# Last stage of a graph network: seven block products in another order, weight sums moved, a residual buffer for every tile

**Trace summary.** How to read it: one execution, slowest core, us unless ns; L and a number is a source line. 1 busy time by engine, 2 the same in 40 slices (tenths; PEclk the granted TensorE clock), 3 DMA queues, 4 the chain that set the end, 5 groups by cost and what they waited for, 6 DMA issues and landing times.

```text
span 1211.1 us, 14330 instructions
## 1 busy us (share of the span) xinstructions
PE 984.6 (81%) x4630; PEld 787.0 (65%) x4630; DVE 751.2 (62%) x1764; ACT 445.1 (37%) x848; POOL 206.7 (17%) x318
## 2 busy tenths in 40 slices
PE   4798998898899878998899986999986999642340
PEld 2566798797888656776677774777764777532230
DVE  7887844656698668944588633478744788332232
ACT  5667631534447723421333322334301334110111
POOL 3010017415423122101121001021002110000000
PEclk9699999999999899998899998899998999866765
DMA  5447756921248454347342366132486230323232
GB/s 179 78 91 207 212 122 161 207 59 35 89 148 290 164 172 146 96 146 245 119 139 70 116 174 217 35 123 86 121 250 232 91 101 32 112 75 101 78 89 68
DMA packets 61011, 159.79 MB, mean 132 GB/s; under 512 B 19379, under 2 KB 20388, under 8 KB 60734
## 3 DMA queue, kind: packets, MB, share of 16 engines
q1 hardware_dynamic: 33342, 72.17, 20.7%
q0 software_dynamic: 17248, 66.66, 19.2%
q10 hardware_dynamic: 10336, 19.85, 4.9%
HBM read 128.37 MB, written 50.78 MB: 148 GB/s over the span
## 4 chain that ended last, share of the span: by engine, by line
PE 49%; DVE 17%; DMA 16%; ACT 7%; issue 6%; POOL 1%; ACTq 1%; SPq 0%; DVEq 0%; POOLq 0%
PE bank L2038 27%; PE bank L2054 6%; PE bank L1119 5%; DMA res<-y_dram 4%; DMA out<-o 4%; DMA t_dram<-w_piece 4%; PE bank L1151 4%; DMA w_piece<-w_neigh 4%; PE bank L665 3%; PE bank L629 2%; DVE hot_keys L446 1%; ACT squares L1346 1%; DVE hot_src L445 1%; DVE f_st L85 1%; DVE h_stage L1842 1%
## 5 line engine op out<-in xcount | busy, mean ns | idle before, releaser
L2038 PE MATMUL bank<-w_slot,h_stage 128*125 128x512 f32 x1680 | 403.2, 401 | 23.8 <-DVE h_stage L1842 20.4
L2038 PEld LDWEIGHTS bank<-w_slot,h_stage 128*125 128x125 f32 x1680 | 316.0, 189 | 109.2 <-DVE h_stage L1842 26.2
L2054 PE MATMUL bank<-g_rows,a_stage 125*125 125x512 f32 x800 | 217.1, 433 | 110.2 <-DVE o L1984 54.6
L2054 PEld LDWEIGHTS bank<-g_rows,a_stage 125*125 125x125 f32 x800 | 164.0, 208 | 161.0 <-issue 119.9
L1753 ACT ACTIVATE w_slot<-w_piece 128x512 fp32r<-128x512 f32 x104 | 65.0, 625 | 211.4 <-DVE w_piece L1935 120.3
L1664 POOL DMA_DIRECT2D w_piece<-w_neigh x80 | 42.8, 537 | 289.6 <-DVE w_slot L1942 156.8
L1977 DVE TENSOR_TENSOR o<-o,res 125x512 f32<-125x512 f32 x20 | 13.8, 692 | 125.7 <-DMA res<-y_dram 110.6
L1151 PE MATMUL bank<-a_turned,gn 125*128 125x418 f32 x360 | 70.8, 354 | 3.8 <-DVE gn L1011 2.9
L1942 DVE TENSOR_TENSOR w_slot<-w_piece,w_slot 128x512 fp32r<-128x512 f32 x104 | 71.0, 683 | 0.0
L1151 PEld LDWEIGHTS bank<-a_turned,gn 125*128 125x128 f32 x360 | 66.9, 188 | 5.7 <-DVE gn L1011 3.5
L665 PE MATMUL bank<-xt,w 128*128 128x252 f32 x480 | 62.0, 286 | 2.2 <-ACT z_f L303 1.5
(11 more groups left out here) (234 smaller groups left out, 1426.3 us busy)
## 6 DMA issues: line engine op xcount, KB each, us to landing
a_stage<-at_dram SPq DMA_DIRECT2D x40, 625.0 KB, 5.8
w_piece<-w_neigh POOLq DMA_DIRECT2D x80, 256.0 KB, 3.1
w_piece<-w_self POOLq DMA_DIRECT2D x56, 256.0 KB, 3.0
t_dram<-w_piece ACTq DMA_DIRECT2D x32, 256.0 KB, 2.7
w_piece<-t_dram POOLq DMA_DIRECT2D x32, 256.0 KB, 2.9
at_dram<-a_turned SPq DMA_DIRECT2D x10, 625.0 KB, 9.4
dec_y<-x_bd SPq DMA_DIRECT2D x10, 512.0 KB, 4.2
dec_x<-x_ob SPq DMA_DIRECT2D x10, 512.0 KB, 4.7
```

The costliest lines, as they stand in the source:

```text
L2038: mm = pe.matmul(bank(q, i)[0:NT, :], st[m % 3][:, a, k, :], slots[w % 3][:, b, k, :], start=(k == 0 and p == 0), stop=(k == HK - 1 and p ...
L2054: mm = pe.matmul(ps_a[u][0:NT, :], cast(a_st[u][0:NT, k, :]), cast(g[0:NT, h, k, :]), start=(n == 0 and h == 0), stop=(n == T - 1 and h == 1))
```

**Old kernel.**

- time, median of 3: 1209.64 us (1209.62 to 1213.81)
- the profiled execution: 1212.87 us, span of the trace 1211.1 us
- TensorE matmuls busy: 984.6 us, 81% of the span
- VectorE busy: 751.2 us, 62%
- ScalarE busy: 445.1 us, 37%
- transfers: 159.79 MB, mean 132 GB/s

**Task.**

```python
def layer(h, W_self, W_neigh, b):
    agg = segment_sum(h[src], dst, num_segments=1250)
    mean = agg * deg_inv[:, None]
    return h @ W_self + mean @ W_neigh + b

# x: [1250, 1024], result of the first network; weights [1024, 1024]
h = relu(layer(x, W_self0, W_neigh0, b0))
out = layernorm(x + layer(h, W_self1, W_neigh1, b1))
```

**Patch.**

- The seven products come in the order 1, 2, 3, 6, 7, 4, 5 in place of 1, 2, 6, 7, 4 and then 5 and 3 interleaved. The weight sets follow: the set made during the aggregation of the quarter before is now the plain block `b22`, and the set with three pieces, two sums and two stores to memory is made during the products.
- Product 3 is added into `u_rows`, product 6 into both `e_rows` and `u_rows`, so both halves of the aggregation's operand are ready at the end of product 5.
- The bias of the second layer is added to the residual rows in memory by one accumulating transfer, issued from GpSimd's queue between two weight loads in the first quarter. In the second layer VectorE makes one addition per tile in place of two.
- The residual rows of the last quarter have a buffer per tile, in the space of weight slots that are spent by then, and are loaded from the 25th job on; in the third quarter they have five buffers. One of the two count buffers moves, so that it can be loaded earlier.
- Row statistics of the first half of the columns are taken in the third quarter; in the last quarter the small steps (variance, root, reciprocal, shift) are made for two tiles at once, and for one tile at the end.
- The aggregation's matmuls take their operand rows in another order, with finer waits.

```diff
-    PLAIN = [(prod, r) for prod in (1, 2, 6, 7, 4) for r in range(HT)]
-    PAIRED = [(5, 0), (5, 1), (3, 0), (5, 2), (3, 1), (5, 3), (3, 2), (5, 4), (3, 3), (3, 4)]
-    JOBS = PLAIN + PAIRED
+    PRODUCTS = (1, 2, 3, 6, 7, 4, 5)
+    JOBS = [(prod, r) for prod in PRODUCTS for r in range(HT)]
+    PIECES = (1, 1, 1, 3, 2, 2, 1)
+    GROUPS = ((0, 1), (2, 3), (4, 5), (6, 7), (8,), (9,))
...
-    a_st = [tile_at(f"a_stage{u}", [128, T, NT], F32R, s.e_at + 5024 * u) for u in range(2)]
-    res = [tile_at(f"res{u}", [128, 2, 512], F32, s.dec_at + 4096 * u) for u in range(2)]
+    a_st = [tile_at(f"a_stage{u}", [128, T, NT], F32R, (s.bias_at + 4096, s.e_at)[u]) for u in range(2)]
+    x2_res = [tile_at(f"x2_res{n}", [128, 512], F32, s.dec_at + 2048 * n) for n in range(5)]
+    res = [tile_at(f"res{t}", [128, 2, 512], F32, s.slots_at[(1, 2, 0)[t // 4]] + 4096 * (t % 4)) for t in range(T)]
...
-            windows = ((2, (2, 4, 6, 8)), (3, (9, 10, 11, 12)), (4, (13, 14, 15, 16)), (5, (17, 18, 19, 20)), (6, (21, 22, 23, 24)),
-                       (7, (26, 28, 30, 32)))
-        else:
-            windows = ((3, (5, 6, 7, 8)), (4, (10, 11, 12, 13)), (5, (15, 16, 17, 18)), (6, (20, 21, 22, 23)), (7, (26, 28, 30, 32)))
...
+        when = ((2, (2, 3, 4, 5)), (3, (6, 8, 10, 11))) if q == 0 else ((3, (5, 7, 9, 11)),)
+        when += ((4, (12, 13, 14, 15)), (5, (16, 17, 18, 19)), (6, (20, 21, 22, 23)), (7, (25, 26, 27, 28)))
...
-            if t < 2:
-                sp.wait_ge(g_lo, 10 * q + (4, 8)[t])
-            else:
+            if t == 1:
+                sp.wait_ge(g_lo, 10 * q + 5)
+            elif T * q + t >= 2:
                 sp.wait_ge(o_mm, T * q + t - 1)
...
+        def load_both(n):
+
+            sp.wait_ge(p_done, NJ * 3 + (25, 30, 35)[n])
+            for t in range(4 * n, min(4 * n + 4, T)):
+                sp.dma_start(res[t][:, 0, :], io["x2_dram"][t, :, 512:D]).then_inc(both_in[n][0], 16)
+                sp.dma_start(res[t][0:NT, 1, :], io["y_dram"][t, 0:NT, :]).then_inc(both_in[n][0], 16)
...
+            if w == 4:
+                pool.wait_ge(*s.x2_landed[1])
+                pool.dma_start(io["x2_dram"].rearrange("t p d -> (t p) d"), io["sage_b"][1:2, :].to_broadcast([T * 128, D]),
+                               accum_op=ALU.add).then_inc(x2_biased, 16)
...
-                sources = ((b11,), (b21,), (b12, b11, b22), (b22, b12), (b21, t2), (t1,), (b22,))[i]
+                sources = ((b11,), (b21,), (b22,), (b12, b11, b22), (b22, b12), (b21, t2), (t1,))[i]
...
+            if prod == 6:
+                dve.wait_ge(evicted, evictions(q, PLACE[3, r]))
+                dve.tensor_tensor(e[r][0:NT, :], mine, e[r][0:NT, :], ALU.add)
+                dve.tensor_tensor(u2[r][0:NT, :], mine, u2[r][0:NT, :], ALU.add).then_inc(evicted, 1)
             if prod == 7:
                 dve.wait_ge(evicted, evictions(q, PLACE[6, r]))
-                dve.tensor_tensor(e[r][0:NT, :], mine, u2[r][0:NT, :], ALU.add).then_inc(evicted, 1)
+                dve.tensor_tensor(e[r][0:NT, :], mine, e[r][0:NT, :], ALU.add).then_inc(evicted, 1)
...
-            if q == 0 and HT <= i < 2 * HT:
-                first_sums(q, i - HT)
-            if q > 0 and i < HT:
-                first_sums(q, i)
-            if 12 <= i < 12 + HT:
-                third_sum(q, i - 12)
+            start = 3 if q == 0 else 0
+            if start <= i < start + HT:
+                first_sums(q, i - start)
+            if 7 <= i < 7 + HT:
+                fourth_sum(q, i - 7)
             if 17 <= i < 17 + HT:
-                fourth_sum(q, i - 17)
-            if i in (22, 23, 25, 27, 29):
-                first_sum_again(q, (22, 23, 25, 27, 29).index(i))
+                third_sum(q, i - 17)
+            if 27 <= i < 27 + HT:
+                first_sum_again(q, i - 27)
...
-            if q == 3:
+            if q >= 2:
                 dve.wait_ge(o_done, T * q + t + 1)
-                norm_stats(dve, f_step, STEP0 + 8 * t, f_st[0:NT, :, :], f_mv[0:NT, :], f_ve[0:NT, :], f_var,
-                           [res[u][0:NT, 1, :], o[t][0:NT, :]], s.carried)
-                dve.wait_ge(f_var, VAR0 + t + 1)
-                dve.wait_ge(f_root, ROOT0 + t + 1)
-                newton_rstd(dve, f_step, STEP0 + 8 * t + 3, f_rs[u][0:NT, :], f_ve[0:NT, :], f_rt[0:NT, :], f_sc[0:NT, :])
-                norm_shift(dve, f_sh[u][0:NT, :], f_mv[0:NT, :], f_rs[u][0:NT, :], f_norm)
+                dve.bn_stats(f_st[0:NT, t, q - 2, :], o[t][0:NT, :]).then_inc(f_step, 1)
...
-                for n, k in enumerate((0, 1, 2, 3, 5, 6, 7, 8, 9, 4)):
-                    if k == 4:
-                        pe.wait_ge(g_lo, 10 * q + 10)
+                for n, k in enumerate((0, 1, 2, 5, 6, 7, 8, 3, 9, 4)):
+                    if k in (8, 9, 4):
+                        pe.wait_ge(g_lo, 10 * q + {8: 8, 9: 9, 4: 10}[k])
```

More of the change, by code:

```diff
@@ L1494, in sage_block @@
     HT, HK = T // 2, KD // 2
-    PLAIN = [(prod, r) for prod in (1, 2, 6, 7, 4) for r in range(HT)]
-    PAIRED = [(5, 0), (5, 1), (3, 0), (5, 2), (3, 1), (5, 3), (3, 2), (5, 4), (3, 3), (3, 4)]
-    JOBS = PLAIN + PAIRED
-    NJ, NP, SETS = len(JOBS), len(PLAIN), 7
+    PRODUCTS = (1, 2, 3, 6, 7, 4, 5)
+    JOBS = [(prod, r) for prod in PRODUCTS for r in range(HT)]
+    NJ, SETS = len(JOBS), len(PRODUCTS)
     PLACE = {job: i for i, job in enumerate(JOBS)}
-    SET = {1: 0, 2: 1, 6: 2, 7: 3, 4: 4, 5: 5, 3: 6}
-    LAST_OF_SET = [max(i for i, (prod, r) in enumerate(JOBS) if SET[prod] == w) for w in range(SETS)]
+    PIECES = (1, 1, 1, 3, 2, 2, 1)
     FIRST_SET = 2
     RING = 5
+    GROUPS = ((0, 1), (2, 3), (4, 5), (6, 7), (8,), (9,))
     bias_in, rows_in, turned, b_rows = s.bias_in, s.rows_in, s.turned, s.sage_bias
@@ L1517, in sage_block @@
     (f_step, STEP0), (f_var, VAR0), (f_root, ROOT0), (f_norm, NORM0), (f_normed, NORMED0) = s.spent[4:9]
+    x2_in, both_in = s.spent[9:14], s.spent[14:17]
+    x2_biased = sem("x2_biased")
     def tile_at(name, shape, dt, offset):
@@ L1531, in sage_block @@
     o = [tile_at(f"o{t}", [128, 512], F32, s.dec_at + 2048 * (HT + t)) for t in range(T)]
-    a_st = [tile_at(f"a_stage{u}", [128, T, NT], F32R, s.e_at + 5024 * u) for u in range(2)]
-    res = [tile_at(f"res{u}", [128, 2, 512], F32, s.dec_at + 4096 * u) for u in range(2)]
+    a_st = [tile_at(f"a_stage{u}", [128, T, NT], F32R, (s.bias_at + 4096, s.e_at)[u]) for u in range(2)]
+    x2_res = [tile_at(f"x2_res{n}", [128, 512], F32, s.dec_at + 2048 * n) for n in range(5)]
+    res = [tile_at(f"res{t}", [128, 2, 512], F32, s.slots_at[(1, 2, 0)[t // 4]] + 4096 * (t % 4)) for t in range(T)]
     rows = [tile_at(f"h1_rows{u}", [128, 512], F32, s.dec_at + 2048 * u) for u in range(2)]
     at = Map(nc, s.spare_at + 4000 + 2016)
[L1536 to L1539, removed]
+    f_st = at("f_st", [128, T, 2, 6], F32)
+    f_mv = at("f_mv", [128, 2, 2], F32)
+    f_ve, f_rt, f_sc = [at(f"f_{n}", [128, 2], F32) for n in ("ve", "rt", "sc")]
+    f_rs, f_sh = [[at(f"f_{n}{u}", [128, 2], F32) for u in range(2)] for n in ("rs", "sh")]
     assert at.at <= s.dec_at and s.dec_at + 2048 * (HT + T) <= s.bias_at
@@ L1593, in quarter_sets @@
     def quarter_sets(q, i):
-        early, when = [], {}
-        if q == 0:
-            windows = ((2, (2, 4, 6, 8)), (3, (9, 10, 11, 12)), (4, (13, 14, 15, 16)), (5, (17, 18, 19, 20)), (6, (21, 22, 23, 24)),
-                       (7, (26, 28, 30, 32)))
-        else:
-            windows = ((3, (5, 6, 7, 8)), (4, (10, 11, 12, 13)), (5, (15, 16, 17, 18)), (6, (20, 21, 22, 23)), (7, (26, 28, 30, 32)))
-        return [(SETS * q + n, k) for n, at_jobs in windows for k, j in enumerate(at_jobs) if j == i]
+        when = ((2, (2, 3, 4, 5)), (3, (6, 8, 10, 11))) if q == 0 else ((3, (5, 7, 9, 11)),)
+        when += ((4, (12, 13, 14, 15)), (5, (16, 17, 18, 19)), (6, (20, 21, 22, 23)), (7, (25, 26, 27, 28)))
+        return [(SETS * q + n, k) for n, at_jobs in when for k, j in enumerate(at_jobs) if j == i]
     def tile_sets(q, t):
@@ L1613, in _ @@
             sp.wait_ge(landed, count)
-        for layer in range(2):
-            sp.dma_start(b_rows[:, layer, :], io["sage_b"][layer:layer + 1, :].to_broadcast([128, D])).then_inc(bias_in, 16)
+        sp.dma_start(b_rows[:, :], io["sage_b"][0:1, :].to_broadcast([128, D])).then_inc(bias_in, 16)
         def load_counts(q, t):
             u = t % 2
-            if t < 2:
-                sp.wait_ge(g_lo, 10 * q + (4, 8)[t])
-            else:
+            if t == 1:
+                sp.wait_ge(g_lo, 10 * q + 5)
+            elif T * q + t >= 2:
                 sp.wait_ge(o_mm, T * q + t - 1)
@@ L1630, in load_rows @@
             if t < 2:
-                sp.wait_ge(g_lo, 10 + (3, 5)[t])
+                sp.wait_ge(g_lo, 10 + (2, 4)[t])
                 sp.wait_ge(o_out[u], out_count(1, u))
@@ L1635, in load_rows, with load_x2 @@
             sp.dma_start(rows[u][0:NT, :], io["h1_dram"][t, 0:NT, 0:512]).then_inc(rows_in[u], 16)
```

(166 more changed lines are left out.)

33 lines of the change are left out of this document (16 added, 17 removed).

**Forecast.** The prediction took the last aggregation to be bound by stores and residual loads sharing buffers, not by TensorE. Sum: 1210 - 105 (last aggregation) - 38 (other aggregations) + 16 (products) + 15 (bias transfer) = 1098 us, range 1072 to 1128.

**After the run.** New time over old: 0.9309, so faster.

The changed kernel takes 1126.49 us (median of 3 runs, 1124.97 to 1133.16) against 1209.64; the ratio is 0.9309, with a 95% interval of 0.9253 to 0.9364. The profiled execution is the slowest of the three: 1133.16 us, with a span of 1131.3 us.

The account below looks back on a forecast made before the run.

Parts of the forecast that it names:

- the main resource: Last aggregation: a finished tile's store (5.92 us) must land before residual rows load into the same buffer (6.28 us).
- the accumulating transfer: First quarter: adding the bias to 5 MB in memory, on the weight pieces' queue, stalls 15 us.
- the last aggregation is uncoupled from its own stores: Last stretch: residual rows of its own for every tile take 176 us to 70, about 105 us saved.
- two tiles to a step of 19 us: Last aggregation before the change: two tiles go by per store-and-load step of 19 us or so; nine steps fill it.
- The pace of the last aggregation: Last aggregation after the change: 20 matmuls, about 5.0 us, limit a tile; 5.5 us taken, 55 us for ten.
- The end behind the last tile: After VectorE's step on the last tile: the same end as before the change, about 14 us.
- Sums out of the other aggregations: First three aggregations: weight sums leave, with their round trips through memory; 8, 17 and 13 us saved, 38 us.
- More waits among the products: Products of each quarter: weight sums and one more addition in product 6 make VectorE busier; about 4 us each, 16 us.

**Why the prediction was right, and which terms were mis-sized.**

The prediction was 1098 us with a range of 1072 to 1128; measured were 1126.49 us. The way and the main resource were right. The time lies 1.5 us inside the range, and the slowest run, 1133.16 us, outside: that it held is in part luck. Every term of the sum erred to the same side, one of them by about as much as the others together: the accumulating transfer was put at less than half of what it costs.

- **Main cause: the last aggregation is uncoupled from its own stores.** The prediction said that a tile waits for the store of an earlier one (5.9 us) and for residual rows loaded into the freed buffer (6.3 us), and that a buffer per tile would take 105 us off the last stretch. It fell from 176 to 77.4 us, by 98.6. With two buffers put back (and one-tile steps, which alone change nothing: ratio 0.9253 beside 0.9309) it took 165 us and the kernel 1215.16 us, beside 1212.59 of the kernel before. So the buffers carry 88 us of the stretch and the whole net gain; what else the change does costs about as much as it saves.
- **One reading on the way to it was wrong: two tiles to a step of 19 us.** The kernel before finishes one tile in a step. VectorE adds the residual rows of the next tile (L1977) ahead of finishing a tile (L1984), in program order. So a tile is finished only when the store of the tile before it has landed and the next tile's rows have come into that buffer:

```profile
1117.27 0.74 DVE L1984 SCALAR_TENSOR_TENSOR o<-bank,deg_inv,o 125x512 f32<-125x512 f32 x1
...
1136.23 0.69 DVE L1977 TENSOR_TENSOR o<-o,res 125x512 f32<-125x512 f32 x1 [14.28 <-DMA res<-y_dram]
1136.84 0.74 DVE L1984 SCALAR_TENSOR_TENSOR o<-bank,deg_inv,o 125x512 f32<-125x512 f32 x1
```

The forecast did not suffer, as it subtracts from the whole stretch. But two causes meet here, the two buffers and VectorE's order; a kernel with two buffers and the other order was not tried.

- **The pace of the last aggregation, 5.5 us a tile, was somewhat too good.** From the first matmul at 1053.6 us to VectorE's step on the last tile at 1118.9 it is 65 us for ten tiles. TensorE waits 11.8 us there, and its matmuls are busy for 53.4 us, where ten tiles at the 4.9 us of an undisturbed tile make 49; the granted clock is 0.86 over the stretch. A count load took 3.7 to 8.1 us beside the stores, where a tile's matmuls take 4.9 us at full clock; that the stores slow the loads was not tested by itself. The end behind the last tile was 12.4 us, 14 was put.
- **Sums out of the other aggregations: 38 us put, 33.6 measured** (8, 15 and 10.6 us in the first three). The chain of waits in the first of them ran through three round trips of weight pieces before (from 553 to 581 us) and through matmuls and their waits alone after; this part of the change was not taken back by itself.
- **More waits among the products: 4 us a quarter put, 5 to 7 measured** in the last three. The size was near, the reason half right. The prediction gave a busier VectorE as the reason: the weight sums, now among the products, and one more addition per row block of product 6. The sums fit the rows, the addition does not: with it left out the kernel took 1125.26 us beside 1126.49, no change. In the last quarter TensorE waits 5.1 us. Of these 2.5 come where the chain of waits passes through stores and loads of weight pieces, and 2.6 in a loop through ScalarE and VectorE: a weight sum and the next job's rows pass through both engines in program order, 3.74 us from sum to sum, in jobs whose 12 matmuls take 3.06. The kernel before shows the same period of 3.74 us in its first quarter, at jobs where weight sums and row sums meet. That breaking the loop would give the time back was not tried.
- **The accumulating transfer of 5 MB: 15 us put, 31.5 measured; this term failed.** The prediction had a row to start from (transfers of 500 KB that took 24.8 us to land when ten pairs were queued) but no sum stood behind the 15 us. Little of the transfer was hidden: it ran 38.9 us, the first weight piece behind it was needed at once, VectorE stood 33.6 us at its sum and TensorE 32.2. Without the transfer (and the bias) the kernel took 1094.97 us. Two things make the stall. The smaller is order: with the pieces on another queue 22.7 us of idle were left, and the kernel took 1122.09 us, not clear of noise beside 1126.49. The larger is that the transfer takes the engines that all queues share, whose time went to its queue for 95% of 40 us: a piece of 256 KB on another queue still took 13.0 us in place of 3, and ScalarE's stores beside the transfer 12.7 us, 2.3 otherwise. The Trainium skill, "DMA: Bandwidth & Descriptors", section "Issuing engines are not separate DMA queues", says that transfers end up on the same 16 engines whichever engine started them; the trace agrees, with these 12.7 us. Cut into ten and spread over two quarters, the same bytes still cost 22 us of the 31.5 (1117.26 us), since a weight piece behind a tenth lands in up to 7.9 us in place of 3 and is needed as soon as it lands.

With the measured terms the sum is 1210 - 98.6 - 33.6 + 18 for the products of three quarters + 34 for the first quarter = 1130 us, the span of the profiled execution being 1131.3. The stretches cover the whole stage, so this must come out; it shows where the time went and not why.

**What to carry to other kernels.**

When a chain of waits repeats store, load, finish, look for the buffer that ties them together, and for the order in which an engine uses it: here the loads needed only space that other data had left, and 88 us of the last stretch (165 with two buffers, 77.4 with ten) hung on it. Work moved off an engine onto a transfer is not free if the transfer fills the shared engines next to loads that are needed soon (31.5 us here); ask what lands late while it runs, and whether that has slack, before counting any of it as hidden. Where two engines hand work back and forth in program order, add up the loop between two hand-overs, not each engine's busy time: taking one addition out beside the loop gave nothing here (1125.26 us beside 1126.49).

**What the runs showed of the hardware.**

The accumulating transfer moved 5.24 MB in 38.9 us, 135 GB/s of result, while its queue, weight pieces included, took 95% of the transfer engines' time. After the stall the clock had to come back, as these stretches of the changed kernel show (granted clock is the third number from the end):

```profile
454.00:494.00 40.00, 6.74 (x22) 4.73 (x20) 3.41 (x6) 1.25 (x2) 4.54 (x7) 0.62 0.99 180
497.00:500.00 3.00, 2.71 (x6) 2.13 (x7) 2.33 (x5) 1.14 (x2) 1.06 (x2) 0.50 0.09 22
503.00:513.00 10.00, 10.00 (x44) 7.86 (x43) 9.54 (x16) 3.19 (x7) 3.19 (x6) 1.00 0.44 148
```

With TensorE nearly idle the granted clock was 0.62 on average, and the first matmuls after the stall ran at 0.50, the lower of the two levels (1.2 GHz of 2.4): six in 2.71 us, where at 1.00 it is 44 in 10 us. So this stall costs a little more than its length. The Trainium skill, "TensorE: Matmul & The Clock Gate", section "What's actually happening", has the throttled state as the default that activity releases; the trace agrees, with 0.50 at 497 us and 1.00 from 503 us on. In the last aggregation the clock fell too: behind waits of 3.71 and 3.64 us two tiles took 12.4 and 12.3 us at a granted clock of 0.75 and 0.76, the other pairs 9.56 us at 1.00.
